# Mixture-of-experts ending of a decoder layer: adding scatters into one row per token, whole tiles loaded ahead of the blank rows

## The edit

`parts` has one row for each token, is cleared by two transfers, and the scatters add to it; a tile's scatter waits until those of the tile before it have landed. The tiles beyond the last real one, and rows that belong to nobody, go to one shared spare block. At the end one array is read, half of it by SyncE's queue and half by ScalarE's. The tables are made in four parts (3, 6, 6 and 9 tiles) in place of three; the first nine tiles hold only whole blocks, and tiles 3 to 6 are loaded ahead of the writes of the blank rows. Behind the ninth, big (B) and small (S) tiles alternate as BSSBS. Repeated waits for the same semaphore value in the attention loop are left out.

```diff
+MID = -(-(2 * S * NB - NE * (TW - 1)) // TW)
-SPARE = MAXT * TW
+SPARE = TW
+ORDER = "B" * MID + "BSSBS" * ((BIG - MID) // 2)
-    parts = nc.dram_tensor("parts", (SPARE + 2 * NB * S, D), f32).ap()
+    parts = nc.dram_tensor("parts", (SPARE + NB * S, D), f32).ap()

 # SyncE
+            sp.dma_start(parts[SPARE:SPARE + NB * S].rearrange("(s b) d -> s b d", b=NB),
+                         blank[:, 0:D].unsqueeze(1).to_broadcast([P, NB, D])).then_inc(s_cleared, 16)
+            sp.dma_start(parts[0:SPARE].rearrange("(s b) d -> s b d", b=HALVES),
+                         blank[:, 0:D].unsqueeze(1).to_broadcast([P, HALVES, D])).then_inc(s_cleared, 16)
 ...
             for t in range(FULL):
                 tile_load(t)
+            sp.wait_ge(s_tables, 2)
+            for g in range(1, NG):
+                sp.wait_ge(s_scat[g], 16 * 2 * (EDGE[g + 1] - EDGE[g]))
+            for t in range(FULL, NX):
+                tile_load(t)
             sp.wait_ge(s_pad, 1)
             for e in range(NE):
                 behind = sp.value_load(pad[0:1, e:e + 1], min_val=0, max_val=NE * CAP - TW)
                 sp.dma_start(bkt[bass.ds(behind, P), :], blank[:]).then_inc(s_padded, 16)
-            sp.wait_ge(s_tables, 2)
-            for g in range(1, NG):
-                sp.wait_ge(s_scat[g], 16 * 2 * (EDGE[g + 1] - EDGE[g]))
+            for t in range(NX, MID):
+                tile_load(t)
             sp.wait_ge(s_padded, 16 * NE)
-            for t in range(FULL, MAXT):
+            sp.wait_ge(s_tables, 3)
+            for t in range(MID, MAXT):
                 tile_load(t)
 ...
-            for g in range(NB // GT):
-                sp.dma_start(PT[0][:, GT * g:GT * g + GT, :],
-                             parts[SPARE:SPARE + NB * S]...[:, GT * g:GT * g + GT, :]).then_inc(s_yld[g], 16)
+            for g in range(0, NB // GT, 2):
+                sp.dma_start(rows_all[:, GT * g:GT * g + GT, :],
+                             parts[SPARE:]...[:, GT * g:GT * g + GT, :]).then_inc(s_yld[g], 16)

 # GpSimd
-            pool.iota(ids_i[:], [[P, NB], [NB * S, 2]], base=SPARE, channel_multiplier=1)
-            pool.iota(spare_i[:], [[TW, MAXT], [P, HALVES]], base=0, channel_multiplier=1)
+            pool.iota(ids_i[:], [[P, NB], [0, 2]], base=SPARE, channel_multiplier=1)
+            pool.iota(spare_i[:], [[0, MAXT], [P, HALVES]], base=0, channel_multiplier=1)
 ...
             def put(t):
                 pool.wait_ge(s_home, t + 1)
+                if t == 0:
+                    pool.wait_ge(s_cleared, 32)
+                for f in range(halves(t - 1) if t else 0):
+                    pool.wait_ge(s_put[(t - 1) % 2][f], 16 * put_of((t - 1) % 2, f, t))
                 for f in range(halves(t)):
                     pool.wait_ge(s_y, upto(t) + f + 1)
                     pool.nop(nofuse=True)
                     pool.indirect_dma_start(parts, bass.IndirectOffsetOnAxis(ap=home[:, t, f:f + 1], axis=0),
-                                            Y[t % 2][:, f, :], None).then_inc(s_put[t % 2][f], 16)
+                                            Y[t % 2][:, f, :], None, compute_op=ALU.add).then_inc(s_put[t % 2][f], 16)
 ...
-                if g % 2 == 0:
-                    sum_of_choices(g + 1)

 # ScalarE (VectorE's mx0 to mx3 in the same way)
                     u = int(step[-1])
-                    act.wait_ge(s_sc, 4 * b + 4)
-                    if past(b, 2):
-                        act.wait_ge(s_pv, 4 * b - 4)
+                    if u == 0:
+                        act.wait_ge(s_sc, 4 * b + 4)
+                        if past(b, 2):
+                            act.wait_ge(s_pv, 4 * b - 4)

 # VectorE
-            def big_tiles():
-                over_steps(total[:], 0, ALU.is_gt)
-                ...
-                tables(FULL, BIG)
+            def whole_tiles():
+                over_steps(total[:], 1, ALU.is_ge)
+                small(dve.tensor_tensor(ntile[:], ntile[:], used[:], ALU.subtract))
+                starts(FULL)
+                tables(FULL, MID)
+            def big_tiles(part):
+                if part == 0:
+                    ...
+                    return
+                small(dve.tensor_tensor(ntile[:], ntile[:], used[:], ALU.subtract))
+                starts(MID)
+                ...
+                tables(MID, BIG)
 ...
             hidden_low(0)
-            big_tiles()
+            whole_tiles()
 ...
-                if t == FULL:
+                if t in (FULL, FULL + 1):
+                    big_tiles(t - FULL)
+                if t == FULL + 2:
                     small_tiles()
 ...
-                if g % 2 == 0:
-                    dve.wait_ge(s_yld[g], 32)
-                    small(dve.tensor_tensor(rows_all[:, rows, :], PT[0][:, rows, :], PT[1][:, rows, :], ALU.add))
-                else:
-                    dve.wait_ge(s_fadd, g // 2 + 1)
+                dve.wait_ge(s_yld[g], 16)
```

More of the change, by code:

```diff
@@ L217, in decoder_layer @@
         EW_v = EW[:].rearrange("q e l (p n) -> q e l p n", p=2)
-        PT = [EW[:, 2 * k:2 * k + 2, :, :].rearrange("q e l n -> q (e l n)").bitcast(f32)
-              .rearrange("q (b d) -> q b d", b=NB) for k in range(2)]
         EWF = [scratch[:, 2048 + 1024 * p:3072 + 1024 * p] for p in range(2)]
@@ L283, in decoder_layer @@
         s_pad, s_padded = sem("s_pad"), sem("s_padded")
+        s_cleared = sem("s_cleared")
         s_tld = [sem(f"s_tld{k}") for k in range(NX)]
@@ L293, in decoder_layer @@
         s_fy, s_outs = sem("s_fy"), sem("s_outs")
-        s_fadd, s_fnm = sem("s_fadd"), sem("s_fnm")
+        s_fnm = sem("s_fnm")
         B_XC, B_QV, B_KK, B_QK, B_ST, B_O, B_S0, B_AO, B_X1, B_KV = 4, 0, 7, 0, 1, 3, 4, 6, 3, 2
@@ L306, in halves, with slot, put_of @@
         def halves(t):
-            return HALVES if t < BIG else 1
+            return HALVES if ORDER[t] == "B" else 1
+        def slot(t):
+            return ORDER[:t].count(ORDER[t]) + BIG * (ORDER[t] == "S")
         def upto(t):
-            return HALVES * min(t, BIG) + max(t - BIG, 0)
-        def put_of(r, f):
-            return len(range(r, MAXT if f == 0 else BIG, 2))
+            return sum(halves(i) for i in range(t))
+        def put_of(r, f, end=MAXT):
+            return sum(halves(i) > f for i in range(r, end, 2))
         def past(row, back):
@@ L394, in tile_load @@
                     sp.wait_ge(s_y, upto(t - NX + 1))
-                if t == BIG:
-                    sp.wait_ge(s_tables, 3)
+                if slot(t) == BIG:
+                    sp.wait_ge(s_tables, 4)
                 n = halves(t)
-                first = sp.value_load(base[0:1, t:t + 1], min_val=0, max_val=NE * CAP)
+                first = sp.value_load(base[0:1, slot(t):slot(t) + 1], min_val=0, max_val=NE * CAP)
                 sp.dma_start(TX[t % NX][:, 0:n, :], rows_of(bass.ds(first, n * P), n)).then_inc(s_tld[t % NX], 16)
@@ L420, in _ @@
                     sp.wait_ge(s_put[r][f], 16 * put_of(r, f))
-            for g in range(NB // GT):
-                sp.dma_start(PT[0][:, GT * g:GT * g + GT, :],
-                             parts[SPARE:SPARE + NB * S].rearrange("(s b) d -> s b d", b=NB)[:, GT * g:GT * g + GT, :])\
-                  .then_inc(s_yld[g], 16)
+            for g in range(0, NB // GT, 2):
+                sp.dma_start(rows_all[:, GT * g:GT * g + GT, :],
+                             parts[SPARE:].rearrange("(s b) d -> s b d", b=NB)[:, GT * g:GT * g + GT, :]).then_inc(s_yld[g], 16)
             for g in range(NB // GT):
@@ L469, in _ @@
             pool.iota(along_i[:], [[1, 32]], base=0, channel_multiplier=0).then_inc(s_cst, 1)
-            pool.iota(ids_i[:], [[P, NB], [NB * S, 2]], base=SPARE, channel_multiplier=1).then_inc(s_cst, 1)
-            pool.iota(spare_i[:], [[TW, MAXT], [P, HALVES]], base=0, channel_multiplier=1).then_inc(s_cst, 1)
+            pool.iota(ids_i[:], [[P, NB], [0, 2]], base=SPARE, channel_multiplier=1).then_inc(s_cst, 1)
+            pool.iota(spare_i[:], [[0, MAXT], [P, HALVES]], base=0, channel_multiplier=1).then_inc(s_cst, 1)
             pool.wait_ge(s_cst, 18)
@@ L767, in _ @@
                     act.wait_ge(s_put[r][f], 16 * put_of(r, f))
[L768 to L771, removed]
+            for g in range(1, NB // GT, 2):
+                act.dma_start(rows_all[:, GT * g:GT * g + GT, :],
+                              parts[SPARE:].rearrange("(s b) d -> s b d", b=NB)[:, GT * g:GT * g + GT, :]).then_inc(s_yld[g], 16)
             for b in range(NB):
@@ L918, in tables @@
                 small(dve.tensor_scalar(texp[:, lo:hi], texp_f[:, lo:hi], float(NE - 1), None, ALU.min))
-                rows = halves(lo) * P
+                rows = TW if lo < BIG else P
                 small(dve.scalar_tensor_tensor(origin[:, 0:NE], start[:], -float(rows), ecap[:], ALU.mult, ALU.add))
@@ L943, in full_tiles @@
                 small(dve.tensor_tensor(used[:], room[:], ntile[:], ALU.min))
-            def big_tiles():
```

(35 more changed lines are left out.)

## What the kernel has to compute

```python
x = _layernorm(x + attn(x))           # linear attention, 16 heads of 16
x = _layernorm(x + xattn(x, ctx))     # softmax attention over each sequence's 128 rows of ctx
x = _layernorm(x + ffn(x))

def ffn(x):                           # 8 experts, 2 of them for each token, hidden width 512
    logits = gelu(xt @ wg1 + bg1) @ wg2
    top_vals, top_idx = top_k(softmax(logits), 2)
    gates = zeros.at[arange(n)[:, None], top_idx].set(top_vals)
    h = gelu(einsum('nd,edh->enh', xt, w_in))
    o = einsum('enh,ehd->end', h, w_out)
    return einsum('ne,end->nd', gates, o)
```

## Where the time went without the edit

| | |
|---|---|
| time, median of 3 executions | 433.92 us (431.9 to 434.96) |
| profiled execution: time, span | 433.29 us, 431.4 us |
| busy share of the span | PE 83%, DVE 71%, ACT 52%, POOL 51% |
| granted TensorE clock, mean | 0.932 |
| matmul busy time, 345 to 370 us | 25.00 of 25 us |
| matmul busy time, 370 to 395 us | 22.96 of 25 us |
| `bkt<-blank`, 8 issues by SyncE | 279.38 to 287.72 us |
| first scatter into `parts`, last one | 292.00 us, 403.27 us |

### One profiled run, no edit

How to read it: one execution, slowest core, us unless ns; L and a number is a source line. 1 busy time by engine, 2 the same in 40 slices (tenths; PEclk the granted TensorE clock), 3 DMA queues, 4 the chain that set the end, 5 groups by cost and what they waited for, 6 DMA issues and landing times. The chain is left out here.

```text
span 431.4 us, 12382 instructions
## 1 busy us (share of the span) xinstructions
PE 356.0 (83%) x4040; PEld 285.4 (66%) x4040; DVE 306.6 (71%) x890; ACT 224.5 (52%) x528; POOL 220.3 (51%) x286
## 2 busy tenths in 40 slices
PE   2977999999999999999898776769999999989200
PEld 1655787787877777777776454558889999867100
DVE  3776898888888888888578774585776665644193
ACT  3424666667666666666657254433644445333034
POOL 8344457576565756566437882445133333422173
PEclk9999999999999999999889695699999999999855
DMA  7520012220122202221012333147223222310393
GB/s 212 184 76 26 11 65 75 76 73 32 46 75 77 75 5 71 77 75 50 2 51 77 100 113 101 69 169 208 86 74 87 85 76 75 100 50 27 124 376 122
DMA packets 21228, 38.35 MB, mean 89 GB/s; under 512 B 3536, under 2 KB 10960, under 8 KB 21168
## 3 DMA queue, kind: packets, MB, share of 16 engines
q1 hardware_dynamic: 16608, 26.05, 19.5%
q0 software_dynamic: 3408, 9.41, 6.0%
q10 hardware_dynamic: 1152, 2.10, 1.3%
HBM read 24.70 MB, written 12.84 MB: 87 GB/s over the span
## 5 line engine op out<-in xcount | busy, mean ns | idle before, releaser
L566 POOL DMA_INDIRECT parts<-QKT,rows_all x39 | 38.1, 977 | 79.1 <-DVE QKT L1158 73.7
L326 PE MATMUL bank<-QS,EW 128*128 128x256 f16 (+1 forms) x384 | 61.2, 260 | 6.5 <-DVE XB L972 6.5
L482 POOL TENSOR_TENSOR rstd<-veps,neghalf 128x1 f32<-128x1 f32 x48 | 38.4, 800 | 38.4 <-DVE veps L834 38.2
L1150 DVE TENSOR_TENSOR R<-scratch,QV 128x512 f16<-128x512 f32 x39 | 26.8, 691 | 39.6 <-ACT scratch L754 31.6
L1321 PE MATMUL bank<-EW,QV 128*128 x312 | 49.2, 274 | 3.9 <-issue 3.3
L326 PE MATMUL bank<-XB,EW 128*128 128x256 f16 (+1 forms) x192 | 48.3, 259 | 0.0
L754 ACT ACTIVATE scratch<-bank 128x512 f32<-128x512 f32 x39 | 23.4, 600 | 44.9 <-PE bank L326 44.9
L326 PEld LDWEIGHTS bank<-QS,EW 128*128 x384 | 37.1, 99 | 12.8 <-issue 7.5
L497 POOL DMA_INDIRECT bkt<-REC,dest x32 | 32.8, 1026 | 22.0 <-DVE REC L876 13.7
L1077 DVE TENSOR_REDUCE NM<-bank 128x4 bf16<-128x512 f32 x64 | 39.6, 678 | 1.2 <-PE bank L1473 1.1
L1321 PEld LDWEIGHTS bank<-EW,QV 128*128 128x128 f16 x312 | 29.9, 98 | 12.4 <-issue 7.6
(11 more groups left out here) (234 smaller groups left out, 954.3 us busy)
## 6 DMA issues: line engine op xcount, KB each, us to landing
scratch<-w_in SPq DMA_DIRECT2D x8, 512.0 KB, 3.3
scratch<-w_out SPq DMA_DIRECT2D x8, 512.0 KB, 3.5
rows_all<-bkt SPq DMA_DIRECT2D x15, 262.0 KB, 3.1
XC<-x SPq DMA_DIRECT2D x16, 128.0 KB, 3.3
XC<-ctx SPq DMA_DIRECT2D x16, 128.0 KB, 3.2
EW<-parts SPq DMA_DIRECT2D x8, 256.0 KB, 6.8
EW<-parts ACTq DMA_DIRECT2D x8, 256.0 KB, 7.4
out<-rows_all SPq DMA_DIRECT2D x8, 256.0 KB, 2.1
```

The costliest lines, as they stand in the source:

```text
L326: last = pe.matmul(dst, a(c), b(c), start=(c == 0 and i == 0), stop=(c == n - 1 and i == 2))
L482: pool.tensor_tensor(rstd[n][p][:], veps[n][p][:], neghalf[:, 0:1], ALU.pow).then_inc(s_rs[n], 1)
L566: pool.indirect_dma_start(parts, bass.IndirectOffsetOnAxis(ap=home[:, t, f:f + 1], axis=0), Y[t % 2][:, f, :], None).then_inc(s_put[t % 2] ...
L1150: dve.tensor_tensor(HL[t % 2][:, part, 0:n * P], HF[t % 2][:, part, 0:n * P], HH[t % 2][:, part, 0:n * P], ALU.subtract).then_inc(s_hl, 1)
```

## Timing with the edit

Run time went up by 5.1%.

| | before | after |
|---|---|---|
| time, median of 10 executions | 433.8 us (431.73 to 435.07) | 455.94 us (452.68 to 457.88) |
| profiled execution: time, span | 433.29 us, 431.4 us | 453.92 us, 452.1 us |
| first scatter into `parts` is issued | 292.00 us | 289.03 us |
| last scatter has landed, reading back starts | 405.73 us | 432.65 us |
| from there to the end of the span | 25.7 us | 19.5 us |

The changed kernel is slower: the ratio of after to before is 1.0512 (95% interval 1.0481 to 1.0543). The two spans differ by 20.7 us, and the three stretches of the table add up to that: the first scatter comes 3.0 us earlier, the ending is 6.2 us shorter, and the stretch between them, from the first scatter to the last landing, grows from 113.7 to 143.6 us, by 29.9 us. The loss lies in the tile loop alone.

The account below looks back on a forecast made before the run. The tile loop was taken as bound by the matmul engine, the ending by the vector engine and the reads. Terms -2 -6.5 -1.5 -0.5 +0.5 +3.5 sum to -6.5 us, giving 427.4 us, 8 times in 10 between 420 and 437.

Parts of the forecast that it names:

- the chain hides in the loop: Tile loop: with each scatter awaiting the last landing, a small tile needs 3.9 us against 4.1, a big one 5.1 against 5.7.
- The strongest way to the other side: Tile loop: adding scatters land in 5 us, not 2.9, and set the pace; about 15 us, 442 us; slower by over 1%: 0.16.
- Head of the tile loop: Before the tile split: twenty-seven small vector operations become seventeen, and the matmul engine keeps most of the gain; minus 2 us.
- Ending: Final reading back: one array of 2 MB and no sum, about 9.5 us in place of 15.7; with earlier first landing, minus 6.5.
- Alternating tiles: Tile loop: small tiles placed between big ones should have their short waits covered; minus 1.5 us.
- repeated waits: Attention loop: fewer repeated waits; minus 0.5 us.
- clearing: Beside the gate's scatters: clearing 2.3 MB; plus 0.5 us.
- Serial end of the chain: End of the tile loop: the last small tile waits for the big tile's two scatters and then lands; plus 3.5 us.

## Review

### Why the prediction was wrong

The prediction was 427.4 us, with a range of 420 to 437; the kernel took 455.9 us.

**The main cause.** The scatters form one chain, each tile's waiting until those of the tile before have landed, and with adding scatters a link of that chain is longer than the matmul engine's work on a tile. A big tile's link measured 6.84 us on average, where big tiles had followed one another at 5.68 us when the matmul engine set the pace (5.47 us over the whole loop, the quick first ones included); a small one's measured 4.65 us against about 4.1 us (3.65 us over the whole loop). So the stretch from the first scatter to the reading back of `parts` took 143.6 us instead of 113.7: 29.9 us more, against 3.0 us won ahead of it and 6.2 us won behind it. Two runs show that it takes both factors. With the waits kept but plain writes in place of adds, the kernel took 425.5 us; with adds kept but no wait between tiles (each choice of a token in rows of its own), it took 426.3 us; with both, 455.9 us, where the kernel before stands at 433. The same stretch took 114.4 us in the trace of either, and 111.7 us with the new tables and tile order but neither adds nor waits: each factor alone adds 2.7 us, both together 31.9 us.

**The step that failed: "the chain hides in the loop".** It compared an estimated link of 3.9 us for a small tile and 5.1 us for a big one with 4.1 and 5.7 us. All three terms of the link were too small. The landing was put at 3.6 us, of which 0.7 us for the adding was a guess that no run of the kernel before shows; it measured 3.9 us at the median and 3.8 us in the undisturbed small links. For the step from a landing to the next issue the link of 3.9 us leaves 0.3 us, and it takes 0.7 to 0.8 us (the scatter issued at 386.38 landed 3.8 us later, and the next was issued at 390.90). The second scatter of a big tile starts 1.86 us behind the first, not about 1.2, since GpSimd is busy 1.55 us with an adding scatter. With these, a small link is 3.8 + 0.7 = 4.5 us and a big one 1.86 + 3.8 + 0.75 = 6.4 us, both above the matmul engine's pace; later landings, up to 5.8 us, bring the means to 4.65 and 6.84 us. The trace of before has no scatter that waits for another's landing, so the step between them could not be read there; it should have been bounded, where only 0.2 us (small) and 0.6 us (big) stood between the estimate and the loop's pace. The spread of the landings, 2.4 to 4.5 us before, stayed out of the sum too.

**The strongest way to the other side was this very mechanism, with too small a price.** It asked for a landing of 5 us, took links of 6.4 us (big) and 5.3 us (small), and gave 442 us. Over 15 big tiles and 8 small ones these links make 138 us, close to the 139.8 us measured; the landing was set too long and the rest of the link too short, so that the agreement is luck. The price of 15 us does not follow even from its own terms: 15 times 0.7 us and 9 times 1.2 us are 21 us. And the chain was set against a steady 5.7 and 4.1 us, though over the loop of before the same intervals took 111.3 us and not the 118 us that this pace gives. Part of that are the first three intervals, which took 17.4 us before (3.9, 3.9 and 9.6) and take 22.0 us now (8.4, 6.9 and 6.7).

**Head of the tile loop: right.** The prediction gave 2 us for fewer small operations ahead of the tile split. The matmul engine's wait there fell from 3.53 to 1.45 us, by 2.1 us. (The first scatter comes 3.0 us earlier; the rest is within what the starts differ by from run to run, 287.7 to 290.8 us in the five kernels that share this head.) Timeline of the matmul engine after, at the same place:

```profile
285.99 0.28 PE L331 MATMUL bank<-QS,EW 128*128 128x256 f16 x1 [1.45 <-DVE XB L996]
```

**Ending: right.** The prediction gave 6.5 us for one array in place of two and no sum; from the start of the reads to the end of the span it fell from 25.7 to 19.5 us, by 6.2 us. The timeline of after shows the vector engine starting 3.41 us behind the reads at 432.65 and going through a group every 1.14 us, where a pair of groups took 3.6 us before:

```profile
436.06 0.75 DVE L1220 BATCH_NORM_STATS2 fst<-rows_all 128x6 f32<-128x256 f32 x2 [13.75 <-DMA rows_all<-parts]
436.73 0.30 DVE L1223 BATCH_NORM_AGGREGATE fmv<-fst 128x2 f32<-128x6 f32 x2
437.07 0.17 DVE L1225 TENSOR_SCALAR fve<-fmv 128x2 f32<-128x2 f32 x1
437.14 0.74 DVE L1220 BATCH_NORM_STATS2 fst<-rows_all 128x6 f32<-128x256 f32 x2
```

**Alternating tiles, repeated waits, clearing: small, as forecast.** The prediction gave 1.5 us less for the alternation, 0.5 us less for the repeated waits and 0.5 us more for the clearing. With the new tables, loads, tile order and left-out waits, but scatters and ending as before, the stretch of scatters was 2.0 us shorter than before and the whole kernel took 429.6 us, a ratio of 0.991 (0.988 to 0.995). How much of this the alternation, the earlier loads and the left-out waits each bring was not separated. Clearing 2.3 MB costs at most little: the first 260 us hold 228.60 us of matmul work after and 228.51 us before.

**Serial end of the chain: in the right place, not needed for the outcome.** The prediction gave 3.5 us for the last small tile waiting on the big tile's two scatters. From the last big tile's first scatter to the small one's is 6.40 us in the changed kernel and 3.72 us with adds but no waits, so the wait itself is 2.7 us there; with plain writes it is 4.47 against 2.52 us. In the changed kernel the whole chain runs late, and this step is one link like the others.

**Why the tiles must be ordered.** The Trainium skill, "DMA: Bandwidth & Descriptors", section "Rules for kernel authors", says that an accumulating transfer reads its destination and writes it later, that nothing holds the bytes in between, and that one should wait for the earlier transfer's semaphore. No run here shows what happens without that wait on shared rows; the kernel that dropped it gave each choice its own rows.

### What to carry to other kernels

When every transfer must wait for the landing of the one before, write down the whole link, that is, time on the issuing engine for each transfer, landing, and the step from landing to the next issue, and hold it against the pace of the loop with the measured spread; here 0.6 us missing from a small link and 1.3 us from a big one separated a chain thought hidden from 30 us lost. A transfer that adds is not the same transfer: take its times from a run, not from the plain one's. And where two changes each cost little, as the wait and the add did here, try them together before trusting the sum.

### What the runs showed of the hardware

- An indirect scatter of 128 rows of 1 KB keeps GpSimd busy for 1.555 us when it adds and about 0.96 us when it writes, and lands 3.9 us after its issue against 2.5 to 3.0 us (medians of 39 in each of six traces).
- When GpSimd waits for a scatter's landing before it issues the next, 0.7 to 0.8 us lie between the two (from 386.38 + 3.8 to 390.90, and from 326.21 + 5.1 to 332.11). What this time consists of is not shown.
- It moves in three times the packets for the same bytes. These are the lines of GpSimd's queue, with packets, MB and share of 16 engines; first the kernel before (71 scatters, all plain):

```profile
q0 software_dynamic: 3408, 9.41, 6.0%
```

and then the changed kernel (32 plain, 39 adding):

```profile
q0 software_dynamic: 7152, 9.41, 12.5%
```

That is 48 packets for a plain scatter (3408 / 71) and 144 for an adding one ((7152 - 32 x 48) / 39), and twice the time of the DMA engines. This extra traffic by itself cost little here: the kernel with adds and no wait between tiles took 426.3 us.

- The median landing of a plain scatter was 2.5 us in the kernel whose tiles waited in turn and 2.9 and 3.0 us in the two that did not wait. The cause of this difference is open.
